# TensorE's order behind the projection of C: decays, scores, states, outputs

### Which function is being tuned?

```python
xBC = causal_conv4(layernorm(u) @ W_in.T)           # x, B, C; B and C: 32 heads x 64 states
# in chunks of l tokens, per head:
Y_diag = einsum('bclhn,bcshn,bhcls,bcshp->bclhp', Cc, Bc, Lmat, Xc)   # scores C.B, times decays Lmat, times x
states = einsum('bclhn,bhcl,bclhp->bchpn', Bc, decay_states, Xc)      # B times weighted x
S = S * d_c + s_c                                                     # scan over the chunks
Y_off  = einsum('bclhn,bchpn,bhcl->bclhp', Cc, prevs, exp(A_cum))     # C times the state before
y = (Y_diag + Y_off + D * x) * silu(z)
u = u + y @ W_out.T
return u + quantized_linear(layernorm(u))
```

### What was edited?

The decays move from behind the states to ahead of the scores. The wait for the copy of BTK moves with them, out of the states, which now follow it in TensorE's order. The semaphore that counts TensorE's steps of a pair gets the new order of names. The last pair, behind the loop, is changed in the same way.

```diff
-        b_pe = Steps(sem("b_pe"), "t s n d", lead=2)
+        b_pe = Steps(sem("b_pe"), "t d s n", lead=2)
@@ states
                 pe.wait_ge(b_dve.sem, b_dve.after("carry", g))
-                pe.wait_ge(b_act.sem, b_act.after("btk", g))
@@
-            def decays(e, h):
+            def decays(e, h, g):
+                pe.wait_ge(b_act.sem, b_act.after("btk", g))
                 pe.wait_ge(ld_rows[e], (h + 1) * (ROW_DMAS * 16))
@@ the loop over turns, behind the projection of C
                     if has_back:
+                        decays(eb, hb, gb)
                         scores(tb, eb, gb, out_earlier(b, v))
                         states(bb, back, gb)
-                        decays(eb, hb)
                     if has_out:
                         outputs(bo, old, go)
@@ behind the loop
             tokens(pair_turn(last, NP - 1, True), 1, NG - 1)
+            decays(1, NG // 2 - 1, NG - 1)
             scores(pair_turn(last, NP - 1, True), 1, NG - 1, NG - 3)
             states(last, NP - 1, NG - 1)
-            decays(1, NG // 2 - 1)
             outputs(last, NP - 2, NG - 2)
```

### What does the profiler show before the change?

One profiled execution on the slowest core, in us unless ns is written; L12 is line 12 of the kernel. 1 busy time (PEld: TensorE's weight loads), 2 busy tenths in 40 slices (PEclk: granted clock), 3 DMA queues, 4 the chain that ended last, 5 costly groups with the idle time before them and its releaser, 6 DMA issues.

```text
span 1755.0 us, 83211 instructions
## 1 busy us (share of the span) xinstructions
PE 1622.3 (92%) x36130; PEld 1339.1 (76%) x36130; DVE 1381.4 (79%) x2632; ACT 1330.5 (76%) x2398; POOL 1230.3 (70%) x1226
## 2 busy tenths in 40 slices
PE   3797999999999999999999999999999999999983
PEld 2676878878787887878788787878878787887762
DVE  4677778788787878878787887878788787878776
ACT  5876878787887878787787878878787887877760
POOL 2455577877777787777778777777877767787751
PEclk8899999999999999999999999999999999999995
DMA  7000212112031211203130120313112031211211
GB/s 172 21 22 20 81 24 86 28 34 83 20 89 30 74 40 36 82 21 88 30 87 26 40 78 20 89 31 86 27 35 83 20 88 30 65 37 43 63 53 41
DMA packets 174123, 93.10 MB, mean 53 GB/s; under 512 B 78530, under 2 KB 169538, under 8 KB 173762
## 3 DMA queue, kind: packets, MB, share of 16 engines
q1 hardware_dynamic: 172498, 87.41, 18.1%
q10 hardware_dynamic: 1264, 0.38, 0.1%
HBM read 51.56 MB, written 36.18 MB: 50 GB/s over the span
## 4 chain that ended last, share of the span: by engine, by line
PE 48%; POOL 19%; DVE 13%; ACT 10%; issue 9%; DMA 1%; SPq 0%; ACTq 0%; POOLq 0%; DVEq 0%
PE ps L1485 23%; POOL BB L892 6%; PE ps L1468 5%; PE ps L1538 5%; POOL CC L892 4%; PE ps L1515 3%; PE ps L1526 3%; DVE TAP L560 3%; POOL XW L908 3%; PE ps L1553 3%; ACT TAP L1178 3%; PE ps L1625 2%; PE ps L1558 2%; ACT BB L1170 2%; POOL XQ L1005 1%
## 5 line engine op out<-in xcount | busy, mean ns | idle before, releaser
L1485 PE MATMUL ps<-UT,WALL 128*128 128x260 f16 (+1 forms) x6912 | 863.7, 274 | 39.5 <-DVE TAP L560 37.0
L1485 PEld LDWEIGHTS ps<-UT,WALL 128*128 128x128 f16 x6912 | 648.4, 98 | 161.6 <-DVE TAP L560 52.0
L892 POOL TENSOR_TENSOR BB<-BB,TAP 128x512 f32<-128x512 f32 x256 | 326.6, 1276 | 269.4 <-DVE TAP L560 263.4
L560 DVE SCALAR_TENSOR_TENSOR TAP<-ps,PAR,TAP 128x512 f32<-128x512 f32 x544 | 403.9, 742 | 0.0
L892 POOL TENSOR_TENSOR CC<-CC,TAP 128x512 f32<-128x512 f32 x256 | 326.4, 1275 | 100.3 <-DVE TAP L560 99.9
L1170 ACT ACTIVATE BB<-ps,PAR 128x512 f32<-128x512 f32 x256 | 198.9, 777 | 234.0 <-PE ps L1485 234.0
L1178 ACT ACTIVATE TAP<-ps,PAR 128x512 f32<-128x512 f32 x544 | 372.1, 684 | 0.0
L557 DVE SCALAR_TENSOR_TENSOR CC<-ps,PAR,CC 128x512 f32<-128x512 f32 x256 | 191.9, 750 | 147.5 <-ACT TAP L1178 146.9
L557 DVE SCALAR_TENSOR_TENSOR BB<-ps,PAR,BB 128x512 f32<-128x512 f32 x256 | 191.9, 749 | 91.6 <-ACT TAP L1178 85.0
L1170 ACT ACTIVATE CC<-ps,PAR 128x512 f32<-128x512 f32 x256 | 200.6, 784 | 38.8 <-PE ps L1485 36.8
L1538 PEld LDWEIGHTS ps<-CC,BB 64*64 64x64 f32 x8192 | 145.6, 134 | 70.9 <-issue 70.9
(11 more groups left out here) (168 smaller groups left out, 2137.0 us busy)
## 6 DMA issues: line engine op xcount, KB each, us to landing
yo_d<-YSB SPq DMA_DIRECT2D x256, 64.0 KB
LNU<-in_L_attn_u SPq DMA_DIRECT2D x16, 512.0 KB
yd_d<-YSB SPq DMA_DIRECT2D x256, 32.0 KB
EU<-ecs_d SPq DMA_DIRECT2D x32, 256.0 KB
YDO<-yo_d SPq DMA_DIRECT2D x128, 64.0 KB
EU<-in_L_attn_u SPq DMA_DIRECT2D x16, 512.0 KB, 4.5
out<-XRB SPq DMA_DIRECT2D x32, 256.0 KB, 2.2
YDO<-yd_d SPq DMA_DIRECT2D x30, 256.0 KB
```

The lines of the kernel that those rows point to most:

```text
L560: v_.scalar_tensor_tensor(t, tap(src, 1), par[:, 1:2], t, ALU.mult, ALU.add).then_inc(f_dve.sem, 1)
L892: g_.tensor_tensor(dst, dst, TAP[tile][:, :], ALU.add).then_inc(f_pool.sem, 1)
L1485: i = mm(dst, w[:, k, wp, :], utp[:, k, up, cols], start=n == 0, stop=n == KT * len(PARTS) - 1, skip_group_check=quadrant)
```

### How fast was the old version?

| | |
|---|---|
| time, median of 3 runs | 1757.67 us (1757.02 to 1758.33) |
| the profiled execution | 1756.96 us, span 1755.0 us |
| granted TensorE clock, mean | 0.977 of full speed |
| TensorE (PE) busy | 1622.3 us, 92% |
| TensorE weight loads (PEld) busy | 1339.1 us, 76% |
| VectorE (DVE) busy | 1381.4 us, 79% |
| ScalarE (ACT) busy | 1330.5 us, 76% |
| GpSimd (POOL) busy | 1230.3 us, 70% |
| the chain that ended last | PE 48%, POOL 19%, DVE 13%, ACT 10%, issue 9% |

### What was predicted before the run?

TensorE, busy 92% of the span, was taken as the bound. About 1.7 us a block of BTK waits, less CC's return, gave net some 1.4 us, 22 us in 16 blocks: 1779 us, between 1764 and 1793.

### What happened to the run time?

Change in run time: +1.5%.

The changed kernel took 1784.97 us, the median of 4 runs (1781.70 to 1788.59), against 1757.88 us before (1757.02 to 1758.33): a ratio of 1.0153, with a 95% interval of 1.0138 to 1.0167. It is 27 us slower, inside the range of the prediction. Its runs lie within 6.9 us of each other, those of the kernel before within 1.3.

A forecast was written before the change was run, and what follows sets the result against it.

The forecast's parts named there:

- Where TensorE waits for BTK: Ahead of the decays, right behind the projection of C: about 0.35 us in six turns a block, five on the chain.
- nothing extra between the two projections: Turns where TensorE runs no extra work between projecting B and C; ScalarE's BTK copy then ends late, about 0.35 us wait.
- What that wait costs: At the decays: about 1.7 us a block, recurring as ScalarE's next passes shift; net some 1.4, 22 us in 16 blocks.
- What comes back from the scores' wait for GpSimd's CC: At the scores: a third to a half of 15.4 us (about 1 us a block) goes, as decays run in its place.
- Removes no work: In TensorE's order: the change removes no work, only puts the decays and their BTK wait ahead of the scores.
- LM starting earlier: At ScalarE, which waited 20.0 us for LM: frees little, as its next passes wait for TensorE anyway.

### Why was the prediction right on the time and wrong on most of the sum?

The prediction named 1779 us, between 1764 and 1793, from one mechanism: the decays' wait for ScalarE's copy of BTK, no longer hidden behind the scores, some 22 us net. Measured were 1785.0 us against 1757.9, 27 us more. The main cause of the measured outcome is another one: TensorE's instructions arrive late. Idle time without a releaser rises from 4.8 to 27.7 us. All of the 23 pauses over 0.3 us from 150 us on end 1.24 to 1.61 us behind a packet of the queue that brings TensorE's instructions, and all stand at the same place of a group of 256 of TensorE's records, which is what one packet brings (a page of instructions).

- **Where TensorE waits for BTK: right; how long: near, in part by luck.** Forecast were six waits of 0.35 us a block, in turns with nothing extra between the two projections, which would be 34 us in all; of these five a block, 27 us, were taken to lie on the chain. The changed kernel shows 26.7 us in all, in 110 waits of 0.24 us on average, 105 of them in seven of the 16 pairs of a block. TensorE goes on 0.06 us behind the copy's end, where 0.1 was taken.
- **What that wait costs: the step that failed.** The prediction let it recur in nearly full size, net of CC's share. With the wait alone put ahead of the scores, in the old order, TensorE stood still for 28.0 us and the kernel took 1768.8 us against 1758.8: 10 us. Three added matmuls in the same turns, in the place of the wait, showed the same, as 30 us more of TensorE's busy time cost 15. Part of it is absorbed: with the wait alone, TensorE's waits for VectorE's tap sums fell from 37.0 to 29.1 us, and the scores' for GpSimd's CC from 15.4 to 11.1.
- **What comes back from the scores' wait for GpSimd's CC: undersized.** A third to a half of 15.4 us was expected; the wait fell to 3.4, so 12 us.
- **"Removes no work": true, but the order changes what the work costs.** With the scores first, the decays second, and then states and outputs, so without the wait, the kernel took 1748.6 us, 10 us less than before. The run from the scores to the next projection took 1.85 us instead of 1.94, and in the changed kernel the run from the decays on takes 1.85 us too.
- **The supply of instructions: not seen at all.** The wait alone costs 10 us, and the decays second, the nearest order without the wait, save 10: the two add up to nothing, but decays first with their wait cost 27. What the combination has and neither part has are the pauses, 27.7 us against 2.6 and 4.7. That they are paid about in full is shown by thinner data loads: in the changed kernel 9.3 us of pauses and 9.2 us of time went, by the medians, while the kernel before, with 4.4 us of pauses left, did not gain (ratio 1.0000, 0.9990 to 1.0009). That they hang on the pages of instructions is shown by 128 added instructions ahead of the loop: the pauses moved, from mostly 900 to 1500 us to mostly 300 to 900. By this sum the pauses carry some 23 of the 27 us. TensorE's waits and busy time in the two profiled executions, whose spans are 29.4 us apart, agree with it: 22.9 us more of pauses, 26.2 more for BTK and 5.2 more for LM, less 11.0 for CC, 4.2 for the tap sums and 8.8 of busy time, are 30.3. The 4 us that the sum leaves are about the size of the longer wait for LM; that this wait is what costs them is not shown.
- **LM starting earlier: little, as forecast.** ScalarE's wait for the decays, 20.0 us before, fell to 0.5, and no gain can be seen from it. What was not foreseen is that TensorE's transposes of the next tokens now wait 5.6 us for LM, against 0.4 before.

So the time came out near the forecast by luck, because three errors nearly cancelled: a wait taken at 22 us instead of 10, a gain of 10 us from the order not seen, and some 23 us of late instructions not seen.

On that queue, the Trainium skill (Runtime: NRT & Kernel Launch, "Instruction fetch mechanics") says that an engine's instructions are refilled in blocks of 16 KiB, 256 instructions, while it executes, and that crossing a block is mostly hidden. The trace agrees on the block (287 packets, 4.70 MB), and on the hiding for the kernel before (4.8 us of pauses in 1755); in the changed kernel 27.7 us were not hidden.

What stays open is why the decays first, with their wait, make the pages late. The packets waited for in the 23 pauses start 2.3 to 4.6 us after TensorE entered the 256 instructions before, against a median of 1.0 us for the other packets, and once started take no longer; so it is the start that comes late, and no run shows what holds it. Two conjectures fell, and one explains a part. Two more matmuls a turn, which made the run of short matmuls longer, left 24.7 us of pauses. Moving the scores' waits ahead of the decays left 32.4, and cost another 23 us, as the wait for BTK then took 51.0 us. Thinner loads left 18.4, so data transfers explain a third at most; moving the pages alone, with the 128 added instructions, took as much off (18.2 left). The decays ahead without a wait for BTK were not tried, as in these kernels they go into the same psT that BTK is copied from.

### What carries over to other kernels?

Idle time that the profile puts down to "issue", inside a row of like matmuls, is worth a look at the instruction queue's packets: here TensorE lost more to the arrival of its instructions (some 23 us) than to the wait that the change was judged by (10 us). A new wait need not cost its idle time (28 us of it cost 10 here); to find its price, place the wait alone, and the order alone, and see whether the two add up. Put a wait where work that doesn't need it can run first: the same decays behind the scores instead of ahead of them made 36 us of difference.

### What did the runs show of the hardware?

- In the changed kernel TensorE resumes 1.24 to 1.61 us behind the end of the instruction packet that it waited for, and the packets themselves take 1.1 us on average.
- The same groups of small matmuls took a different time in another order: with the states next to the outputs and the decays ahead of both, the run took 1.85 us a turn, with the decays between them 1.94.
- After the longest pause, 2.70 us in the changed kernel with two more matmuls a turn, the granted clock fell to its lower level (1.2 of 2.4 GHz); after the longest of the changed kernel itself, 2.39 us, it stayed at 1.00. The windows of the former show the fall (stretch, its length, busy time of PE, PEld, DVE, ACT and POOL with their instructions, granted clock, DMA share, GB/s): 1.00 up to the end of the pause, 0.64 on average behind it; and one projection took 2.77 us, not 1.48.

```profile
950.00:953.90 3.90, 1.37 (x36) 1.00 (x25) 3.83 (x7) 1.13 (x3) 2.10 (x3) 1.00 0.78 238
954.00:958.00 4.00, 3.94 (x26) 2.82 (x27) 1.41 (x2) 2.79 (x5) 0.52 (x2) 0.64 0.52 161
```

```profile
954.06 0.60 PE L1485 MATMUL ps<-UT,WALL 128*128 128x256 f16 x4 [2.70 <-issue]
...
955.10 2.77 PE L1485 MATMUL ps<-UT,WALL 128*128 128x260 f16 x12
```
